# Turning the second half's attention output product round, in a one-layer vision tower

### What is the reference?

```python
out = out.transpose(0, 2, 1, 3).reshape(b, s, H * DH)     # 16 heads x 64
h = h + (out @ w_out.T + residual)                         # attention output product
x = layernorm(h)
probs = softmax(x @ gate_w.T + gate_b, axis=tokens)        # router: each of 32 experts
vals, idx = top_k(probs over tokens, 8)                    # picks 8 tokens of an image
merged = einsum('bked,bke->bed', x[idx], vals)             # one row per expert and image
o = w2(gelu(w1(merged)))                                   # 32 experts, all fp32
h = h + scatter_add(o * vals)
```

### What was edited?

For the second half `combine` takes the head result `oT` as weights and the output weights as data. A pair's share is then three products (128, 40 and 128 tokens on partitions, 256 columns of data each) instead of two (256 channels on partitions, 296 token columns each). The sums stand in banks 2 and 3 with tokens on partitions, and VectorE adds them from there to the residual. The second half's copies to `aoT` and its `turn_back` are gone. `merge(0)`, which writes the same banks, waits for the last residual addition, and the first bias loads wait for the last product. The first half is unchanged.

```diff
-        def back(half, k):
-            if half:
-                return bank[(0, 1, 4)[k]][:, 0:D]
+        def back(k):
             return bank[6 + k // 2][:, (k % 2) * D:(k % 2 + 1) * D]
+
+        def summed(k):
+            return bank[2 + k % 2][:, (k // 2) * D:(k // 2 + 1) * D]
...
-            sp.wait_ge(s_otm, 2 * NM)
+            sp.wait_ge(s_bk, 5)
...
             def combine(half, m):
 
                 pe.wait_ge(s_ooe, half * NM + m + 1)
-                if m == 0 and half:
-                    pe.wait_ge(s_ote, 2)
+                if half:
+                    if m == 0:
+                        pe.wait_ge(s_ote, 2)
+                    for k in (0, 2, 1):
+                        t, lo, n, at_ = parts(1)[k]
+                        last = mm(summed(k)[lo:lo + n, :], oT[:, m % 2, at_:at_ + n], wo_sb[:, m, :],
+                                  start=(m == 0 and k != 2), stop=(m == NM - 1), skip_group_check=True)
+                        if m == NM - 1 and k:
+                            last.then_inc(s_bk, 1)
+                        if m < NM - 1 and k == 1:
+                            last.then_inc(s_otm, 1)
+                    return
                 for c in range(2):
                     last = mm(bank[2 + c][:, 0:HN], wo_sb[:, m, c * 128:(c + 1) * 128], oT[:, m % 2, :],
                               start=(m == 0), stop=(m == NM - 1))
...
                 else:
-                    pe.wait_ge(s_ote, 4)
+                    pe.wait_ge(s_h1, 5)
...
             heads(1, 6)
             heads(1, 7)
-            for k in range(3):
-                turn_back(1, k)
             turn_pm(0)
...
             def h1_tile(k):
 
                 t, lo, n, _ = parts(1)[k]
-                dve.wait_ge(s_bk, 3 + k + 1)
-                v.tensor_tensor(resid[lo:lo + n, t, :], back(1, k)[lo:lo + n, :], resid[lo:lo + n, t, :],
+                dve.wait_ge(s_bk, 5 if k == 1 else 4)
+                v.tensor_tensor(resid[lo:lo + n, t, :], summed(k)[lo:lo + n, :], resid[lo:lo + n, t, :],
                                 ALU.add).then_inc(s_h1, 1)
...
             router_pick(0)
-            attn_out(1)
             h1_tile(0)
             h1_tile(1)
```

More of the change, by code:

```diff
@@ L589, in heads_out, with attn_out @@
                 act.activation(oT[:, m % 2, :], bank[m % 2][:, 0:HN], ACT.Copy).then_inc(s_ooe, 1)
-            def attn_out(half):
-                act.wait_ge(s_otm, NM * (half + 1))
+            def attn_out():
+                act.wait_ge(s_otm, NM)
                 act.wait_ge(s_ct, 4)
-                if half:
-                    act.wait_ge(s_bk, 3)
                 act.activation(aoT[:, 1, :], bank[3][:, 0:HN], ACT.Copy).then_inc(s_ote, 1)
@@ L663, in _ @@
             heads_out(0, 7)
-            attn_out(0)
+            attn_out()
             for b in range(HB):
@@ L878, in heads, with turn_back @@
                     combine(half, m)
-            def turn_back(half, k):
-                t, lo, n, at_ = parts(half)[k]
+            def turn_back(k):
+                t, lo, n, at_ = parts(0)[k]
                 if k == 0:
-                    pe.wait_ge(s_ote, 2 * half + 2)
-                    if half == 0:
-                        pe.wait_ge(s_pte, 16)
+                    pe.wait_ge(s_ote, 2)
+                    pe.wait_ge(s_pte, 16)
                 for c in range(2):
-                    last = tr(back(half, k)[0:lo + n, c * 128:(c + 1) * 128], aoT[:, c, at_ - lo:at_ + n], ident[:, :])
+                    last = tr(back(k)[0:lo + n, c * 128:(c + 1) * 128], aoT[:, c, at_ - lo:at_ + n], ident[:, :])
                 last.then_inc(s_bk, 1)
@@ L1020, in _ @@
             for k in range(3):
-                turn_back(0, k)
+                turn_back(k)
             for m in range(1, 5):
@@ L1316, in z_odd_out, with attn_out @@
                               bank[1 + 2 * (b % 2)][:, 0:HN].rearrange("p (m s) -> p m s", m=NM)).then_inc(s_ze1, 1)
-            def attn_out(half):
-                dve.wait_ge(s_otm, NM * (half + 1))
+            def attn_out():
+                dve.wait_ge(s_otm, NM)
                 dve.wait_ge(s_ct, 4)
-                if half:
-                    dve.wait_ge(s_bk, 3)
                 v.tensor_copy(aoT[:, 0, :], bank[2][:, 0:HN]).then_inc(s_ote, 1)
@@ L1331, in h1_first @@
                 r = slice(TAIL_AT[0], TAIL_AT[0] + TAIL)
-                v.tensor_tensor(resid[r, 2, :], back(0, 2)[r, :], resid[r, 2, :], ALU.add).then_inc(s_h1, 1)
+                v.tensor_tensor(resid[r, 2, :], back(2)[r, :], resid[r, 2, :], ALU.add).then_inc(s_h1, 1)
             def h1_tile(k):
                 t, lo, n, _ = parts(1)[k]
-                dve.wait_ge(s_bk, 3 + k + 1)
-                v.tensor_tensor(resid[lo:lo + n, t, :], back(1, k)[lo:lo + n, :], resid[lo:lo + n, t, :],
+                dve.wait_ge(s_bk, 5 if k == 1 else 4)
+                v.tensor_tensor(resid[lo:lo + n, t, :], summed(k)[lo:lo + n, :], resid[lo:lo + n, t, :],
                                 ALU.add).then_inc(s_h1, 1)
```

### What does the profiler show before the change?

One profiled execution on the slowest core, in us unless ns is written; L12 is line 12 of the kernel. 1 busy time (PEld: TensorE's weight loads), 2 busy tenths in 40 slices (PEclk: granted clock), 3 DMA queues, 4 the chain that ended last, 5 costly groups with the idle time before them and its releaser, 6 DMA issues.

```text
span 290.2 us, 4974 instructions
## 1 busy us (share of the span) xinstructions
PE 246.7 (85%) x2048; PEld 141.3 (49%) x2048; DVE 109.6 (38%) x241; ACT 69.5 (24%) x136; POOL 68.5 (24%) x79
## 2 busy tenths in 40 slices
PE   0388997999999999999999798989686589489974
PEld 0366553656666665455752444453162155065452
DVE  2778579499966403535630221120020023020012
ACT  4762661403336443322131101010100100000100
POOL 8152587879931300110305000000000000000000
PEclk9999999999999999999999999999699799689999
DMA  6999430000000599911709999999999999999922
GB/s 221 422 407 410 163 155 2 0 3 2 0 2 0 190 416 411 400 66 15 282 2 323 413 364 384 408 379 407 392 407 401 380 407 403 379 404 412 387 84 90
DMA packets 19748, 75.39 MB, mean 260 GB/s; under 512 B 976, under 2 KB 1776, under 8 KB 19472
## 3 DMA queue, kind: packets, MB, share of 16 engines
q1 hardware_dynamic: 19248, 74.72, 66.7%
q10 hardware_dynamic: 480, 0.39, 0.4%
HBM read 74.06 MB, written 0.66 MB: 257 GB/s over the span
## 4 chain that ended last, share of the span: by engine, by line
PE 43%; DMA 27%; SPq 11%; DVE 9%; POOL 4%; issue 3%; ACT 2%; DVEq 0%; POOLq 0%
DMA w_ring<-in_w 25%; PE psum L858 6%; SPq L274 5%; PE psum L795 5%; PE psum L1103 4%; SPq L287 3%; PE psum L849 3%; PE psum L872 3%; PE psum L1133 3%; PE psum L712 3%; DMA tab<-in_tables 2%; DVE w_ring L1276 2%; PE psum L1041 2%; PE psum L816 2%; SPq L279 2%
## 5 line engine op out<-in xcount | busy, mean ns | idle before, releaser
L1103 PE MATMUL psum<-w_ring,r_av 128*32 128x512 f32 x256 | 34.8, 678 | 13.5 <-DMA w_ring<-in_w 13.5
L1518 DVE COPY r_p<-psum 128x512 f32<-128x512 f32 x16 | 11.1, 691 | 82.8 <-PE psum L1124 82.8
L690 ACT ACTIVATE r_p<-psum 128x512 f32<-128x512 f32 x16 | 9.4, 597 | 114.3 <-PE psum L1103 107.2
L1133 PE MATMUL psum<-w_ring,r_p 128*32 128x256 f32 x512 | 30.0, 381 | 1.2 <-DMA w_ring<-in_w 1.2
L712 PE MATMUL psum<-tab 128*128 128x256 f32 x96 | 27.4, 422 | 0.2 <-DVE r_ot L1276 0.2
L1103 PEld LDWEIGHTS psum<-w_ring,r_av 128*32 128x32 f32 x256 | 7.7, 117 | 35.1 <-issue 19.5
L712 PEld LDWEIGHTS psum<-tab 128*128 128x128 f32 x96 | 18.7, 209 | 11.3 <-issue 8.4
L1133 PEld LDWEIGHTS psum<-w_ring,r_p 128*32 128x32 f32 x512 | 16.0, 109 | 14.0 <-issue 5.5
L1276 DVE TENSOR_TENSOR w_ring<-psum,tab 128x592 f32<-128x592 f32 x24 | 18.2, 770 | 8.6 <-PE psum L795 8.5
L795 PE MATMUL psum<-w_ring 128*64 128x296 f32 x128 | 19.3, 422 | 1.9 <-DVE w_ring L1276 1.9
L858 PE MATMUL psum<-r_ot,r_av 128*128 128x296 f32 x64 | 19.7, 435 | 0.4 <-ACT r_ot L589 0.4
(11 more groups left out here) (168 smaller groups left out, 333.6 us busy)
## 6 DMA issues: line engine op xcount, KB each, us to landing
w_ring<-in_w SPq DMA_DIRECT2D x27, 2048.0 KB, 22.7
w_ring<-in_w SPq DMA_DIRECT2D x4, 1536.0 KB, 19.0
w_ring<-in_w SPq DMA_DIRECT2D x4, 512.0 KB, 11.0
r_z<-in_w SPq DMA_DIRECT2D x1, 2048.0 KB, 7.6
r_av<-in_x SPq DMA_DIRECT2D x4, 384.0 KB, 4.7
w_ring<-in_wup SPq DMA_DIRECT2D x1, 1536.0 KB, 10.8
r_av<-in_wvo SPq DMA_DIRECT2D x1, 1536.0 KB, 6.5
w_ring<-in_tokw SPq DMA_DIRECT2D x1, 768.0 KB, 7.3
```

The source lines that it names most:

```text
L1103: last = mm(bank[b0 + n][32 * j:32 * j + 32, :], stage[:, g, 128 * c + 32 * j:128 * c + 32 * j + 32], w1_ring[:, GE * g + j, c * HID + n * ...
L1133: last = mm(bank[3][32 * j:32 * j + 32, 0:D], hT[:, k, 32 * j:32 * j + 32], w2_ring[:, GE * g + j, k * D:(k + 1) * D], start=False, stop=( ...
L1518: v.tensor_copy(hT[:, 4 * k:4 * k + 4, :].rearrange("p k n -> p (k n)"), bank[2][:, :]).then_inc(s_the, 1)
```

### How fast was the old version?

| | |
|---|---|
| Time, median of 3 runs | 292.17 us (291.86 to 293.29) |
| Profiled execution | 292.05 us, span 290.2 us |
| TensorE matmul busy | 246.7 us, 85% of the span |
| TensorE weight load busy | 141.3 us, 49% |
| VectorE busy | 109.6 us, 38% |
| ScalarE busy | 69.5 us, 24% |
| GpSimd busy | 68.5 us, 24% |
| DMA | 75.39 MB, mean 260 GB/s |
| Chain that ended last | PE 43%, DMA 27%, SP queue 11%, VectorE 9% |

### What did the forecast say?

The prediction took TensorE's chain up to the first expert group's product, then the weight stream, to bound the kernel. Sums +2.7 us less 1.4 us removed gave +1.3 us: 293.5 us, range 292.4 to 294.5 us.

### Faster or slower?

The edit cost 1.2% of the run time.

The changed kernel takes 295.81 us (median of 4 runs, 295.6 to 296.07) against 292.1 us before (4 runs, 291.86 to 293.29): a ratio of 1.0119, 95% interval 1.0091 to 1.0148. It is 3.7 us slower, outside the range that was given. The profiled span went from 290.2 to 293.9 us.

What follows compares the result with a forecast made beforehand.

Steps and rivals of the forecast that it cites:

- carried to the end one for one: Weight stream waits for the first expert group's product, so a TensorE shift before it moves the end equally: +1.3 us.
- the copy and the turns: Between the second half's last sum and the routing weights' turns: removing 0.48 and 0.87 us saves 1.4 us with gaps.
- the merge's new wait for the residual addition: After the second half's sums: the last addition comes about 1.3 us later, while TensorE is occupied for 1.7 us.
- VectorE's shorter chain: Up to the normalised rows: shortens about as much as TensorE's, both arriving near 140.72, so no more is gained.
- the 40-token product costs nearly a full one: In each head pair's sums: data columns set the time, so the 40-token product costs nearly a full product.
- The way to a faster kernel that was named: Pair's sums: narrow product hidden under neighbours, 1.1 us a pair, kernel 289.8 us; faster by over 0.5% had chance 0.07.
- the length of a pair's sums: Second half's sums on TensorE: about 1.6 us against 1.26, 0.3 to 0.36 us more a pair, 2.4 to 2.9 over eight.
- a step per instruction: In a pair's sums: about 0.24 us an instruction at 256 data columns against 0.275 at 296; six instructions needed.

### Why the prediction missed

The cause of the loss. The change made the kernel slower by 1.2% (292.1 to 295.81 us) because the second half's sums on TensorE grew by 4.9 us while the work behind them shrank by 1.4 us. Of the 4.94 us, 2.38 are data columns: three products of 256 columns for a head pair instead of two of 296. The other 2.56 us are changes between full and narrow weights: the 40-token product stood between two products of 128 weight columns, which adds two changes a pair, 0.16 us each on average. With that product widened to 104 weight columns and nothing else touched, a pair's sums fell from 1.81 to 1.49 us and the kernel took 293.06 us. With it still narrow but moved next to the head products, which are narrow too (64 columns), in six of the eight pairs, each of those pairs became 0.32 us shorter as well (1.81 to 1.49 us), so it is the change that costs, not the narrowness. What TensorE does in a change was not tested; the traces show that the next weights are loaded only after an idle time of their path.

Point by point:

- That a shift of TensorE between the heads and the first expert group's product is carried to the end one for one was right, to within 0.2 us. The traces lie 3.5 us apart at `turn_pm`, counted from the first half's turns, and 3.7 us at the end, and the weight stream runs at 399 GB/s in both.
- That the copy and the turns lay on the chain and were worth 1.4 us was right: the gap between the last sum and the turns of the routing weights was 1.41 us and is gone.
- That the merge's new wait for the residual addition costs nothing, and that VectorE's shorter chain brings nothing more, was right: from there to the turns of the second half's normalised rows it is 4.69 us in both traces.
- That the 40-token product costs nearly a full one in data time was right: 0.43 us for its two passes, seen by leaving it out (1.49 against 1.06 us a pair). The way to a faster kernel that was named, the narrow product hidden under its neighbours, did not happen: even when it stood right ahead of the head products, a pair with its heads took 2.12 us, against 2.14 us with the product widened.
- The step that failed is the length of a pair's sums, put at 0.3 to 0.36 us more, 2.4 to 2.9 us over eight pairs. It measured 0.62 us more, 4.9 us in all. The term for a change of weight width was missing, put at nothing without a reason. The estimate multiplied a step per instruction, taken from runs of like instructions, by the number of instructions. For products of like width it holds: the kernel with the product widened pays 0.30 us a pair more, 2.4 us in all, and ends at 293.06 us, near the 293.5 us forecast. (The step itself was a little high, 0.24 us: in that kernel six passes more take 2.79 - 1.49 = 1.30 us, 0.22 us each.) What it left out were the 16 changes of weight width, 16 x 0.16 = 2.6 us.

The sign stood in the trace of the kernel before. TensorE counted as busy all the time, but its weight path stood idle for 0.40 to 0.45 us on each way from the 64-column weights of the heads to the 128-column weights of the sums and back, and never inside the sums or inside a pair's heads. The size stood there too: in its chain a pair's sums took 1.19 us behind the heads, and the last two pairs, with no heads between them, 2.21 us instead of 2.38, 0.17 us for the way into the full weights that falls away. Neither is proof: the idle time is longer than the price, behind the short products of the turns and the logits it was 0.21 us or none, and four fillers took 1.06 us behind the merge's products of like width but 0.86 us behind products of 512 data columns. It took kernels in which only the width or the order changed to show the cause.

The Trainium skill, in TensorEngine Tiling (Array Packing), section Tiling Modes, states: "Mode switching requires drain: Changing tiling mode (not just tile) drains the TensorE". The traces agree as far as they show a price, 0.16 us a change on average; that it is a drain they do not show. With the narrow product last in a pair it is also seen that 40 and 64 columns go together without a price (2.12 us for a pair with its heads, 2.14 with the product widened), while a full product behind it brings the price back (3.43 us for the last two pairs, as in the changed kernel).

### What carries over to other kernels?

When a product is turned round, count its weight widths as well as its data columns: here a remainder of 40 tokens cost the data time of a full product, and between full products it added two changes of width. Put such a product next to other narrow ones (40 columns went with 64 here), or widen it with tokens that are computed anyway (40 to 104). A busy TensorE hides this; the idle time of the weight loads, row by row, shows it.

### What was not expected of the hardware?

- A change between 128-column and 40- or 64-column weights cost 0.16 us on average (0.32 us for two), more than a third of a whole fp32 product of 256 data columns (0.43 us). With the product widened, the way from the heads into the full weights took 0.19 us (2 x 1.49 - 2.79); an estimate from it is 0.13 us, the rest of the 0.32, for the way into narrow ones.
- Weights of 104 columns went with those of 128 without any idle time of the weight path, and 40 columns with 64 without a price in the round of a pair.
- A 40-column product next to a head product on other columns was seen to take turns with it, but the round of a pair became only 0.02 us shorter (2.12 against 2.14 us).
